# A gated delta rule written out instead of looped, with the weight split in halves, a new order of issue, and the inverse's identity added by TensorE

**Profiler page.** One profiled execution on the slowest core, in us unless ns is written; L12 is line 12 of the kernel. 1 busy time (PEld: TensorE's weight loads), 2 busy tenths in 40 slices (PEclk: granted clock), 3 DMA queues, 4 the chain that ended last, 5 costly groups with the idle time before them and its releaser, 6 DMA issues. The chain is left out here.

```text
span 5107.6 us, 115745 instructions
## 1 busy us (share of the span) xinstructions
PE 4345.9 (85%) x46054; PEld 3512.6 (69%) x46054; DVE 3308.5 (65%) x6041; ACT 1936.2 (38%) x4093; POOL 1883.2 (37%) x2065
## 2 busy tenths in 40 slices
PE   4788888888888888888888888689998688699998
PEld 4677677677677677677677677577787344477777
DVE  3777777777777777777777778454555455354454
ACT  2444444444444444444444444222222233122222
POOL 1343444344354343444434434233332211133332
PEclk8888898888888888888888889699999789599999
DMA  1000000000000000000000000000000000000000
GB/s 37 4 10 8 4 10 8 4 10 8 4 10 8 4 10 8 4 10 8 4 10 2 10 2 2 30 17 26 26 15 17 1 1 1 30 27 16 27 15 17
DMA packets 20856, 59.67 MB, mean 12 GB/s; under 512 B 4176, under 2 KB 11216, under 8 KB 18128
## 3 DMA queue, kind: packets, MB, share of 16 engines
q1 hardware_dynamic: 20304, 52.09, 3.0%
HBM read 49.98 MB, written 2.10 MB: 10 GB/s over the span
## 5 line engine op out<-in xcount | busy, mean ns | idle before, releaser
L812 DVE SCALAR_TENSOR_TENSOR d_cv<-d_raw,d_tabk,d_cv 128x512 f32<-128x512 f32 x768 | 689.6, 898 | 85.8 <-ACT d_cv L720 67.7
L995 POOL TENSOR_TENSOR d_bh<-d_gm,cf 128x512 f16<-128x512 f32 x128 | 194.5, 1519 | 1117.2 <-DVE d_gm L861 1117.2
L1520 POOL TENSOR_TENSOR f_eil<-f_ea,f_eih 128x512 fp32r<-128x512 f32 x256 | 330.1, 1291 | 711.0 <-ACT f_eih L1489 711.0
L1580 DVE SCALAR_TENSOR_TENSOR f_ea<-f_eth,f_bank 128x512 f32<-128x512 f32 x256 | 176.2, 688 | 468.8 <-ACT f_eth L1503 468.8
L1503 ACT ACTIVATE f_eth<-f_bank 128x512 f32<-128x512 f32 x256 | 153.0, 598 | 794.5 <-PE f_bank L222 794.5
L222 PE MATMUL f_bank<-f_xh,f_guh 128*128 128x512 f32 x1024 | 415.4, 406 | 33.5 <-PEq L112 19.9
L222 PE MATMUL f_bank<-f_xl,f_guh 128*128 128x512 f32 x1024 | 407.0, 397 | 0.0
L222 PE MATMUL f_bank<-f_xh,f_gul 128*128 128x512 f32 x1024 | 403.9, 394 | 0.0
L222 PE MATMUL a_bank<-a_xh,a_wh 128*128 128x512 f32 x512 | 234.2, 457 | 140.6 <-issue 116.2
L1535 PE MATMUL f_bank<-f_dph,f_eih 128*128 128x256 f32 x1024 | 331.6, 324 | 13.7 <-POOL f_eil L1520 13.7
L710 ACT ACTIVATE d_raw<-a_bank 128x512 f32<-128x512 f32 x256 | 151.8, 593 | 425.0 <-PE a_bank L222 423.9
(11 more groups left out here) (305 smaller groups left out, 12321.3 us busy)
## 6 DMA issues: line engine op xcount, KB each, us to landing
f_gur<-in_gu SPq DMA_DIRECT2D x16, 1024.0 KB, 4.9
a_wr<-in_w SPq DMA_DIRECT2D x16, 768.0 KB, 4.2
f_dpr<-in_dp SPq DMA_DIRECT2D x16, 512.0 KB, 5.7
a_wor<-in_wout SPq DMA_DIRECT2D x16, 256.0 KB, 4.0
x<-in_x SPq DMA_DIRECT2D x1, 2048.0 KB, 8.4
f_sel<-in_sel SPq DMA_DIRECT2D x16, 128.0 KB, 2.1
out_x<-x SPq DMA_DIRECT2D x1, 2048.0 KB, 7.5
b_wr<-in_wqk SPq DMA_DIRECT2D x1, 1024.0 KB, 4.8
```

The costliest lines, as they stand in the source:

```text
L812: m = nc.vector.scalar_tensor_tensor(y, raw[:, blk, :, j:j + P], tap(s.par, blk, j), y, ALU.mult, ALU.add)
L995: nc.gpsimd.tensor_tensor(bh[:, hs(h), :], bn[:, hs(h), :], tile_of(core.ident, HU), ALU.add).then_inc(M["bh_ready"].handle, 1)
L1520: nc.gpsimd.tensor_tensor(il[:, g, :], a3[:, m % 2, :], ih[:, g, :].bitcast(F32), ALU.subtract).then_inc(M["il"].handle, 1)
L1580: nc.vector.scalar_tensor_tensor(a1[:, m % 2, :], th[:, m % 2, :], 1.0, bank[m % 2][:, :], ALU.add, ALU.mult).then_inc(M["a1"].handle, 1)
```

**Timings so far.**

| quantity | value |
|---|---|
| median of 3 runs | 5112.02 us (5110.07 to 5112.17) |
| profiled execution, its own time | 5109.28 us |
| its span | 5107.6 us |
| TensorE matmuls busy | 4345.9 us, 85% |
| VectorE busy | 3308.5 us, 65% |
| ScalarE busy | 1936.2 us, 38% |
| GpSimd busy | 1883.2 us, 37% |
| instructions | 115745 |

**Computes.**

```python
qkvz = hidden @ W_qkvz            # per key head: q, k, 2 x v, 2 x z, each 128 wide
q, k, v = silu(causal_conv4(q, k, v))
q, k = l2norm(q) * 128 ** -0.5, l2norm(k)
def step(state, inp):             # over the 512 tokens, per value head
    qt, kt, vt, gt, bt = inp
    state = state * exp(gt)
    delta = (vt - kt @ state) * bt
    state = state + outer(kt, delta)
    return state, qt @ state
core = rmsnorm(core) * norm_weight * silu(z)
out = core @ W_out
```

**Modification.** The loop and its opening block become one block of 66 slots, with no clearing and no barrier between heads; a Step now has one running number for all its waits. Clearing semaphores takes ranges of numbers. The weight split is done in halves, W0 (columns of q, k and v) and W1 (columns of z), at places inside the order. The identity of the correction F is added by a matmul and brought out of the bank by ScalarE, where VectorE had added it. A stage of a convolution can be issued tap by tap, and the order of all engines is new.

```diff
 def clear(nc, sems):
-    for s in sems:
-        nc.gpsimd.sem_clear(s)
+    nums = sorted(set(s.num for s in sems))
+    while nums:
+        n = 1
+        while n < len(nums) and nums[n] == nums[0] + n:
+            n += 1
+        nc.gpsimd.sem_clear(range(nums[0], nums[0] + n))
+        nums = nums[n:]
     nc.all_engine_barrier()
...
+    part = lambda half: slice(4 * P, WCOLS) if half else slice(0, 4 * P)
+
+    def split_hi(act, half):
+        nc.scalar.activation(wh[:, :, part(half)], wr[:, :, part(half)], ACT.Copy).then_inc(M["w_hi"].handle, 1)
+
+    def split_lo(pool, h, half):
+        M["w_hi"].wait(pool, h, half + 1)
+        nc.gpsimd.tensor_tensor(wl[:, :, part(half)], wr[:, :, part(half)], wh[:, :, part(half)].bitcast(F32), ALU.subtract
+                                ).then_inc(M["w_lo"].handle, 1)
...
     # TensorE, stages z0 and z1
+            M["w_hi"].wait(pe, s.head, 2)
+            M["w_lo"].wait(pe, s.head, 2)
...
     # TensorE, stage F
                 nc.tensor.matmul(b3(xbank[h]), core.nident_h, tt[:, hs(h), :], start=True, stop=False)
+                nc.tensor.matmul(b3(xbank[h]), core.ident_h, tile_of(core.ident_h, HU), start=False, stop=False)
...
     # ScalarE
+        elif name == "F":
+            for h in halves:
+                M["p_mm"].wait(act, s.k, F_AT + h + 1)
+                M["u_mm"].wait(act, s.k - 1, N_AT + h + 1)
+                nc.scalar.activation(pm[:, hs(h), :], b3(xbank[h]), ACT.Copy).then_inc(M["f_ready"].handle, 1)
...
+        elif name in ("W0", "W1"):
+            half = int(name[1])
+            h = s.head if half else s.head + 1
+            if s.c == (0 if half else CHUNKS - 1) and 0 < h < NUM_K:
+                act.wait_ge(w_loaded, 16 * (h + 1))
+                M["pm_mm"].wait(act, s.k - half, USE["z1" if half else "v1"] + 1)
+                split_hi(act, half)
...
     # VectorE
-        elif name == "F":
-            for h in halves:
-                M["p_mm"].wait(dve, s.k, F_AT + h + 1)
-                nc.vector.tensor_tensor(pm[:, hs(h), :], b3(xbank[h]), tile_of(core.ident, HU), ALU.add
-                                        ).then_inc(M["p_ready"].handle, 1)
...
-        tensor="""c ks|p q|c qs.0|i D|i KK|p k|p v0|p v1|c qs.1|c dl.0|i E|c dl.1|i P0|c o.0|i T0|c o.1|i P1|
-            p sum|i T1|c s.0|i P2|c s.1|i T2|p z0|i P3|p kt|i T3|c gt.0|i P4|c gt.1|i T4|c out.0|i P5|i TR0|
-            c out.1|i T5|p z1|p kc|i TR1|i F|p vt0|p vt1|i N""",
-        vector="""c ks|c qs.0|p qc|i KK|i B|p kc_|c qs.1|p qg|c dl.0|i S|p kg|c dl.1|i V0|i P0|c o.0|c o.1|i V1|i P1|
-            p v0c|p sum|i V2|i P2|c s|i V3|i P3|c ga|i V4|i P4|p v0g|p v1c|i P5|p z0|p kt|p v1g|p z1|i F|c out""",
-        scalar="""p q|p q0|i D|p k|p k0|p qt|p kt_|p sqq|p v0|p v00|p sqk|i T0|c osq.0|i T1|p v1|c osq.1|i T2|
-            p v10|i T3|p v0t|c gt|i T4|p z0|p v1t|i TR0|i T5|p z1|i TR1|p kc|p vt0|p vt1|i N""",
-        gpsimd="""p q|i D0|p k|i BH.0|p v0|i BH.1|i BL.0|c ss|c d2.0|i BL.1|c d2.1|i PT.0|c ro.0|p v1|c ro.1|i PT.1|
-            p sum""").items()}
+        tensor="""c ks|p q|c qs|i D|i KK|p k|c dl.0|p v0|c dl.1|i E|c o.0|i P0|c o.1|i T0|p v1|i P1|c s.0|i T1|
+            c s.1|i P2|i T2|p sum|i P3|p z0|i T3|c gt.0|i P4|c gt.1|i T4|c out.0|i P5|i TR0|c out.1|i T5|
+            p kt|p z1|i TR1|i F|p kc|p vt0|p vt1|i N""",
+        vector="""c ks|c qs.0|p qc.1|c qs.1|p qc.2|p qc.3|i KK|i B|c dl.0|c dl.1|p qg|i S|i V0|c o.0|i P0|p kc_.1|c o.1|
+            i V1|i P1|p kc_.2|p kc_.3|c s.0|i V2|c s.1|i P2|p kg|p v0c.1|i V3|p sum|i P3|p v0c.2|p v0c.3|i V4|c ga.0|i P4|
+            c ga.1|p v0g|i P5|p z0|p v1c|p kt|p v1g|p z1|c out""",
+        scalar="""p q|p q0|p W1|i D|p k|p k0|p qt|p v0|p sqq|i T0|c osq.0|i T1|p kt_|c osq.1|i T2|p sqk|p v00|p v1|p W0|i T3|
+            p v10|p v0t|p z0|c gt|i T4|i TR0|p v1t|i T5|p z1|i TR1|i F|p kc|p vt0|p vt1|i N""",
+        gpsimd="""p q|i D0|p k|p v0|p W1|c ss|i BH.0|i BH.1|p v1|c d2|i BL.0|c ro.0|i BL.1|c ro.1|p sum|p W0|i PT""").items()}
...
+        for t in range(STEPS + 2):
+            extra(engine, t)
+            run = {strand: Step(t - back) for strand, back in (("p", 0), ("i", 1), ("c", 2)) if 0 <= t - back < STEPS}
...
-    block_of([{"p": Step(0, 0, fact=0, weights=0)},
-              {"p": Step(1, 1, fact=0, weights=0), "i": Step(0, 0, fact=0, project=0)}], 0, first=True)
-    clear(nc, handles)
...
-        block_of(runs, i, last=last)
-        clear(nc, handles)
-    with nc.Fori(0, NUM_K // 2 - 1) as i:
-        body(i)
-    body(NUM_K // 2 - 1, last=True)
```

More of the change, by code:

```diff
@@ L30 @@
 RING = 2
-STEPS_A_BODY = 2 * CHUNKS
+STEPS = NUM_K * CHUNKS
 LEAF = 32
@@ L410, in delta_rule @@
         pm_mm=11, raw_ready=4, halo_ready=4, tap_ready=4, conv_ready=4, conv_own=8, tanh_ready=4, gated=4, squared=2, sums_read=1,
-        rk_ready=1, rk_own=2, kt_ready=1, kc_ready=1, z_tanh=2, z_ready=2, v_ready=2, w_hi=1, w_lo=1, fact_ready=1, wo_ready=1,
+        rk_ready=1, rk_own=2, kt_ready=1, kc_ready=1, z_tanh=2, z_ready=2, v_ready=2, w_hi=2, w_lo=2, fact_ready=1, wo_ready=1,
         gm_ready=2, d_mm=2, et_ready=2, kk_mm=2, kqm_ready=2, bn_ready=2, bh_ready=2, bl_ready=2, pt_ready=2,
-        seed_ready=1, tr_mm=3, t_ready=7, p_mm=8, p_ready=8, t_mm=6, u_mm=2, u_next=5, up_ready=5, zeroed=2,
+        seed_ready=1, tr_mm=3, t_ready=7, p_mm=8, p_ready=6, f_ready=2, t_mm=6, u_mm=2, u_next=5, up_ready=5, zeroed=2,
         ks_mm=2, r_ready=2, qs_mm=2, qs_ready=2, dl_mm=2, d1_ready=2, d2_ready=2, s_mm=2, s_scaled=2, s_ready=2,
@@ L450, in delta_rule, with __init__ @@
     class Step:
-        def __init__(self, n, k, fact=-1, weights=-1, project=-1, invert=-1, chain=-1, wo=-1):
+        def __init__(self, n):
             self.c = n % CHUNKS
@@ L458, in __init__ @@
             self.two = n % 2
[L459 to L462, removed]
+            self.head = n // CHUNKS
+            self.par = self.head % 2
+            self.k = n
+            self.chain = n - 2
     def bank_free(eng, s, use):
@@ L482, in pe_stage @@
             if blk == 0:
-                M["w_hi"].wait(pe, s.weights, 1)
-                M["w_lo"].wait(pe, s.weights, 1)
+                M["w_hi"].wait(pe, s.head, 1)
+                M["w_lo"].wait(pe, s.head, 1)
             bank_free(pe, s, name)
@@ L530, in pe_stage @@
                 M["gm_ready"].wait(pe, s.k, h + 1)
-                M["p_ready"].wait(pe, s.k - 1, F_AT + h + 1)
+                M["f_ready"].wait(pe, s.k - 1, h + 1)
                 for u in range(HU * h, HU * h + HU):
@@ L535, in pe_stage @@
         elif name == "KK":
-            M["kc_ready"].wait(pe, s.project)
-            M["gated"].wait(pe, s.project, 1)
+            M["kc_ready"].wait(pe, s.k)
+            M["gated"].wait(pe, s.k, 1)
             for h in halves:
@@ L637, in pe_stage @@
             for h in halves:
-                M["p_ready"].wait(pe, s.k, F_AT + h + 1)
+                M["f_ready"].wait(pe, s.k, h + 1)
                 M["u_next"].wait(pe, s.k, U_FULL)
@@ L662, in pe_stage @@
                 M["qs_ready"].wait(pe, s.k, h + 1)
-                M["u_next"].wait(pe, s.invert, U_FULL + h + 1)
+                M["u_next"].wait(pe, s.k, U_FULL + h + 1)
                 if s.c == 0:
@@ L672, in pe_stage @@
                 M["d1_ready"].wait(pe, s.k, h + 1)
-                M["pt_ready"].wait(pe, s.invert, h + 1)
+                M["pt_ready"].wait(pe, s.k, h + 1)
                 for u in range(HU):
@@ L696, in pe_stage @@
                 M["gt_ready"].wait(pe, s.k, h + 1)
-                M["wo_ready"].wait(pe, s.wo)
+                M["wo_ready"].wait(pe, s.head)
                 for j in range(HB):
@@ L716, in act_stage @@
             M["halo_ready"].wait(act, s.k, blk + 1)
-            M["fact_ready"].wait(act, s.fact)
+            M["fact_ready"].wait(act, s.head)
             M["gated"].wait(act, s.k if blk >= 2 else s.k - 1, (blk - 2) % BLKS + 1)
@@ L805, in dve_stage @@
             M["halo_ready"].wait(dve, s.k, blk + 1)
-            M["fact_ready"].wait(dve, s.fact)
+            M["fact_ready"].wait(dve, s.head)
             y = cv[:, blk % 2, :, :]
             own = M["conv_own"]
-            for j in range(1, TAPS):
+            for j in (halves if len(halves) == 1 else range(1, TAPS)):
                 if j > 1:
@@ L887, in dve_stage @@
             m.then_inc(M["p_ready"].handle, 1)
-        elif name == "F":
-            for h in halves:
-                M["p_mm"].wait(dve, s.k, F_AT + h + 1)
-                nc.vector.tensor_tensor(pm[:, hs(h), :], b3(xbank[h]), tile_of(core.ident, HU), ALU.add
-                                        ).then_inc(M["p_ready"].handle, 1)
         elif name == "ks":
-            M["fact_ready"].wait(dve, s.fact)
+            M["fact_ready"].wait(dve, s.head)
             for h in halves:
                 if s.c == 0:
-                    M["v_ready"].wait(dve, s.project, 2)
+                    M["v_ready"].wait(dve, s.k, 2)
                     M["out_mm"].wait(dve, s.k - 1, h + 1)
```

(151 more changed lines are left out.)

**Outcome.** The edit cost 6.5% of the run time.

The changed kernel takes 5443.8 us (median of 4 runs, 5439.81 to 5448.13) against 5111.05 us before. The ratio is 1.0651, with a 95% interval of 1.0633 to 1.067: slower by 6.5%, where 4936 us had been forecast. The profiled execution has a span of 5438.3 us.

The account below looks back on a forecast made before the run. TensorE was taken to set the pace wherever the engines run freely. 5112 - 92 (ends) - 98 (split) + 49 (identity matmuls) = 4971 us, less a guessed 35 for order and clearing: 4936 us, range 4865 to 4995.

Parts of the forecast that it names:

- Ends of bodies: Delta rule loop: writing it out removes eight inner ends where all engines stop, 8 x 11.5 = 92 us gained.
- The half clock behind a pause: After a loop body's end TensorE restarts at granted clock 0.50, costing about another 2 us under 3.56 us of work.
- The weight split, 98 us: Split between two slots: halved and hidden, 15 of 16 splits save 6.5 us each, 98 us in all.
- Hidden behind work that does not need it: Each half of the weight split is placed behind work not needing it; 15 of 16 splits can be hidden.
- The identity in the inverse's correction F: Added 128x512 matmuls on TensorE cost 0.384 us each, 49 us; VectorE's saving and ScalarE's cost counted as nothing.
- a guess of -35 us together with the clearing: New order removes waits inside the step and lifts the clock; with range clearing, 35 us gained, half a microsecond a step.
- The strongest rival: New order opens 3.5 us waits per step from inverse to state, 224 us, giving about 5160 us; slower overall: 0.03.
- All slower outcomes together: Whole kernel: chance that the change makes it slower, put at 0.03.
- The clearing in ranges: Ends of the four phases: clearing semaphores in ranges shortens them; guessed within the 35 us shared with the order.

**Why the prediction was wrong.**

**The main cause is the new order of issue.** With the order of the kernel before put back on all engines, the changed kernel takes 5092.8 us instead of 5443.8: the order costs 351 us, more than the whole loss of 333 us. Put alone into the old kernel, with its loop and barriers, the new order makes 5111.9 us into 5549.5. The loss is mostly waiting: TensorE is idle for 11.1 us of each step in the changed kernel and for 6.3 us with the old order back, 4.8 of the 5.5 us a step. The rest is a slower clock: over a window of 1300 us the granted clock is 0.81, and with the old order back 0.88, and TensorE's work takes 0.6 us a step longer.

**Where the engines hold each other up.** Each engine works through its list in order. TensorE's transposes of the gated output (gt) stand, in both orders, right behind a matmul of the inverse (T3). The new list of VectorE has the gating itself (ga) behind the next inverse level (V4), which needs that matmul's result by way of ScalarE; the old list had it ahead. TensorE waits 5.75 us a step there, against 2.3 us with the old order back. GpSimd's product PT (the masked, decayed q-k products for the output) was moved to the end of its list, where it runs beside ga, and ga's instructions take 582 ns each. With PT alone moved back, they take 402 ns and the kernel 5330.8 us (113 us less). With ga alone moved ahead of V4, they take 816 ns, and the kernel 5365.1 us (79 us less). With both, 5272.1 us. What the remaining 179 us of the order are is not settled by a run. The trace shows TensorE waiting 2.0 us a step for an inverse level and 1.1 us for the sums of squares, which the old order does not have, and 1.3 us for GpSimd's fp16 copy of the chunk's matrix (bh), which were 0.5 us; against that stands a wait of 2.3 us before the delta matmuls that the new order removed. About 1.1 us a step are the lower clock. None of these was put back by itself.

**Point by point.** The forecast was 5111 less 92 us for the ends of loop bodies, less 98 us for the weight split, plus 49 us for the identity matmuls, less 35 us for the new order and for clearing in ranges: 4936 us. What was measured adds up otherwise: 5111 less 78 for the ends of loop bodies, less 31 for the clearing, nothing for the split, plus 91 for the identity and ScalarE's F (both of these under the old order), plus 351 for the order, is 5444 us.

- Ends of bodies, 92 us: right in kind, a little large. A step with an end in it takes 53.8 us where its like takes 44.0, so eight ends are worth about 78 us (the last was cheaper, 50.2 us). With the old order and the old F the kernel took 110 us less than before, and 31 of them are the clearing, which leaves 79. The half clock behind a pause had been added to it; the step spacing shows no more than 9.8 us in all.
- The weight split, 98 us: this step failed. The halved split gained nothing: with the old order and the old F, a head's four steps took 191.1 us against 191.2 us (four steps of the kernel before without a body's end). Nor was there much to gain: a step with a split took 51.1 us where its neighbours took 48, about 3 us and not the 6.5 us that had been added up from the wait and the low clock, though the neighbours are other chunks and the figure is rough. "Hidden behind work that does not need it" left out that GpSimd's subtraction (2.35 us) slows VectorE: the eight instructions of ga that ran beside it and the product after it took 5.31 us, against 2.25 us in another step, and TensorE waited 3.90 us for them.
- The identity in the inverse's correction F, 49 us for the added matmuls and nothing for moving F from VectorE to ScalarE: the sign was right, the size was not. With F put back besides the order, the kernel takes 5002.0 us instead of 5092.8: 91 us. The matmul itself was over-priced, since it occupies TensorE for 0.22 us and not the 0.384 us of its duration (those overlap); what was missed is that ScalarE does F ahead of its copy of the normalised keys (kc), for which TensorE then waits 0.82 us a step, in part in place of other waits. TensorE's idle time grows by 0.45 us a step and its busy time by 1.0 us, of which 0.44 us is the matmuls and the rest goes with a slightly lower clock.
- The order, a guess of -35 us together with the clearing: this is the step that decided and failed. It was guessed as a gain with no row behind it. It did remove a wait, 2.3 us a step, but opened more. The strongest rival, an order "made for another balance of engines" that opens 3.5 us of waits per step and gives 5160 us, had the kind of mechanism, though it placed the waits on the chain from the inverse to the state and the largest stands before the output. All slower outcomes together were given 3 in 100. The order came out at a cost of 351 / 64 = 5.5 us a step.
- The clearing in ranges: a gain, as said, and with about 31 us near the whole of the 35. Where attention A ends, the pause fell from 10.83 to 1.09 us, and the stages behind it take 1820.0 us instead of 1841.3. Nearly the whole pause was the clearing one by one, which suggests that the ends of loop bodies could have been made cheap without writing out the loop; that was not run.

**The slowing of VectorE by GpSimd** is shown by runs and traces. With GpSimd's PT moved and VectorE's order left alone, an instruction of ga changed from 582 to 402 ns. With ga ahead of V4, one instruction of ga took up to 2.444 us, where the quickest took 0.337, while the weights' low half ran on GpSimd for 2.48 us. The Trainium skill, "SBUF — State Buffer", section "Who interferes with whom", says that a VectorE instruction with two SBUF inputs contends with a GpSimd instruction that reads SBUF, and that this contention is an exclusive lock. The trace agrees: ga has two inputs in SBUF, the GpSimd instructions beside it read SBUF, and a single ga of 2.444 us is about as long as the split beside it. The page gives no price for a row of short instructions; it was read from the runs.

**What to carry to other kernels.**

A new order of issue on in-order engines is not a small trimming term: list, for each stage of the longest queue, what its producer's engine has ahead of it, and price every item there, since two items put back in place gave 3% here. An order can remove one wait and open others elsewhere, so add up all of them. When work is moved to a "free" slot on GpSimd, look at which VectorE instructions with two inputs in SBUF run in that slot. Price a pause by the spacing of like steps with and without it (53.8 against 44.0 us), not by the idle time plus a clock that may be low there anyway.

**What the runs showed of the hardware that was not expected.**

- Clearing the semaphores of one stage one after the other held all engines for about ten microseconds (10.83 us, against 1.09 us when cleared in ranges).
- The same work can take two times in one run: with the old order back, one and the same place in a head took 49.8 us at a granted clock of 0.83 (from 909.2 us) and 42.8 us at 0.96 (from 1108.4 us).
- An fp16 matmul of 512 columns has a duration of 379 ns in the profile but leaves TensorE to the next one after 0.22 us at the full clock (granted 1.00 from 1145 to 1147 us).
- A 128x128 fp32 instruction of VectorE with both tensors in SBUF takes from 0.337 to 2.444 us, depending on what GpSimd does beside it.
